# A vision-transformer block with eight experts: experts 0 and 1 dispatched and multiplied side by side

## The edit

Experts 0 and 1 are dispatched together. Their first chunks are as before. Their last 64 features are no longer produced twice: expert 0 writes them to partitions 0 to 63 and expert 1 to partitions 64 to 127 of the same piece of a bank, as column-tile pairs. VectorE brings them out with one instruction for both. The first product of the two takes its twelve wide matmuls first (expert 1, then 0) and then twelve of 64 rows in row-tile pairs, each with a piece of expert 0 and one of expert 1. ScalarE takes the halves in the order (0,0), (1,0), (0,1), (1,1), written (expert, half). The dispatch of expert 2 comes after the first product of experts 0 and 1, where it was ahead of it. The counts of the semaphores follow.

```diff
+HALVES = [(e, m) for m in range(2) for e in range(2)] + [(e, m) for e in range(2, E) for m in range(2)]
...
+            def dispatch_pair():
+                for e in range(2):
+                    pe.wait_ge(oh_ready, NT * (e + 1))
+                    for t in range(NT):
+                        ins = mm(bank[INTO[e]][:, 0:CAP], xs[:, t, 0:P], oh[:, e, t, :], start=(t == 0), stop=(t == NT - 1))
+                ins.then_inc(xb_acc, 1)
+                for t in range(NT):
+                    for e in range(2):
+                        ins = mm(bank[INTO[0]][e * LAST:(e + 1) * LAST, CAP:2 * CAP], xs[:, t, P:D], oh[:, e, t, :],
+                                 start=(t == 0), stop=(t == NT - 1), skip_group_check=True, tile_position=(0, e * LAST))
+                ins.then_inc(xb_acc, 1)
...
+            def hidden_pair():
+                def to(e, f):
+                    return bank[2 * e + f // (KF // 2)][:, f % (KF // 2) * CAP:(f % (KF // 2) + 1) * CAP]
+                for e in (1, 0):
+                    pe.wait_ge(xbT_ready, 2 - e)
+                    pe.wait_ge(in_fc[e], 16)
+                    for f in range(KF):
+                        mm(to(e, f), fcw[:, e, 0, f * P:(f + 1) * P], xbT[e][:, 0, :], start=(f % (KF // 2) == 0),
+                           stop=False, skip_group_check=True)
+                pe.wait_ge(xbT_ready, inputs_count(1))
+                for f in range(KF):
+                    for e in range(2):
+                        r = slice(e * LAST, (e + 1) * LAST)
+                        ins = mm(to(e, f), fcw[r, e, 1, f * P:(f + 1) * P], xbT[0][r, 1, :], start=False,
+                                 stop=(f % (KF // 2) == KF // 2 - 1), skip_group_check=True, tile_position=(e * LAST, 0))
+                        if f % (KF // 2) == KF // 2 - 1:
+                            ins.then_inc(fc_acc, 1)
...
-            dispatch(0)
-            dispatch(1)
-            pe.wait_ge(xbT_ready, 2)
+            dispatch_pair()
+            hidden_pair()
             dispatch(2)
-            hidden(0)
-            hidden(1)
             project(0)
             hidden(2)
...
-            for e in range(BY_MATMUL):
-                affine(e)
+            def affine_of_pair():
+                for e, c, at in ((1, 0, 0), (0, 0, 0), (0, 1, CAP)):
+                    dve.wait_ge(xb_acc, 2 - e)
+                    V.tensor_scalar(xbT[e][:, c, :], bank[INTO[e]][:, at:at + CAP], ppt[:, PP_LN + 2 * c:PP_LN + 2 * c + 1],
+                                    ppt[:, PP_LN + 2 * c + 1:PP_LN + 2 * c + 2], ALU.mult, ALU.add).then_inc(xbT_ready, 1)
+
+            affine_of_pair()
+            affine(2)
```

More of the change, by code:

```diff
@@ L117, in owners, with hidden_count, inputs_count @@
     return np.stack([np.full(P, e) for e in range(E)] + [e + p // REST for e in range(0, E, QUAD)], axis=1)
+def hidden_count(e, f):
+    return HALVES.index((e, f // (KF // 2))) * (KF // 2) + f % (KF // 2) + 1
+def inputs_count(e):
+    return 2 * max(e, 1) + 1
 def empty_slots():
@@ L530, in _, with gelu @@
                                      scale=(1.0, -1.0)[k]).then_inc(wgt_ready, 1)
[L531 to L542, removed]
+            def gelu(e, m):
+                act.wait_ge(fc_acc, HALVES.index((e, m)) + 1)
+                if e >= HB:
+                    act.wait_ge(pj_acc, QUAD + 1)
+                if e - HB >= QUAD:
+                    act.wait_ge(pj_acc, len(OUTPUTS))
+                for n in range(KF // 2):
+                    f = m * KF // 2 + n
+                    nc.scalar.activation(
+                        hid[:, e % HB, f, :], bank[2 * (e % 2) + m][:, n * CAP:(n + 1) * CAP], ACT.Gelu,
+                        bias=ppt[:, PP_FCB + e * KF + f:PP_FCB + e * KF + f + 1]).then_inc(hid_ready, 1)
+            for e, m in HALVES:
+                gelu(e, m)
         @block.tensor
@@ L813, in transpose_last_slots @@
                 ins.then_inc(rest_acc, 1)
+            def hidden_pair():
[15 more added lines that the diff above has]
+                            ins.then_inc(fc_acc, 1)
             def hidden(e):
-                pe.wait_ge(xbT_ready, 2 * (e + 1))
+                pe.wait_ge(xbT_ready, inputs_count(e))
                 if e >= BY_MATMUL:
@@ L819, in hidden @@
                 pe.wait_ge(in_fc[e], 16)
-                if e >= 2:
-                    pe.wait_ge(hid_ready, KF * (e - 1))
+                pe.wait_ge(hid_ready, hidden_count(e - 2, KF - 1))
                 def to(f):
@@ L844, in project @@
                 for f in range(KF):
-                    pe.wait_ge(hid_ready, KF * last_e + f + 1)
+                    pe.wait_ge(hid_ready, hidden_count(last_e, f))
                     if first_e == last_e:
@@ L873, in _ @@
             project(1)
-            pe.wait_ge(xbT_ready, 4)
+            pe.wait_ge(xbT_ready, inputs_count(1))
             transpose_slots(3)
-            pe.wait_ge(xbT_ready, 6)
+            pe.wait_ge(xbT_ready, inputs_count(2))
             transpose_last_slots(0)
             project(2)
-            pe.wait_ge(xbT_ready, 8)
+            pe.wait_ge(xbT_ready, inputs_count(3))
             transpose_slots(4)
@@ L886, in _ @@
             project(OUTPUTS.index((0, 3)))
-            pe.wait_ge(xbT_ready, 10)
+            pe.wait_ge(xbT_ready, inputs_count(4))
             transpose_slots(5)
@@ L893, in _ @@
             hidden(6)
-            pe.wait_ge(xbT_ready, 12)
+            pe.wait_ge(xbT_ready, inputs_count(5))
             transpose_slots(7)
```

## What the kernel has to compute

```python
xb = jnp.einsum('nec,nd->ecd', sec_mask, xf)                  # dispatch: tokens into the slots of each expert
h = gelu(jnp.einsum('ecd,edf->ecf', xb, fc_w) + fc_b)         # first product, 192 -> 768 features
out = jnp.einsum('ecf,efd->ecd', h, pj_w) + pj_b              # second product, 768 -> 192
y = jnp.einsum('nec,ecd->nd', cb_weight, out)                 # back to the tokens
```

## Baseline

| | |
|---|---|
| median of 3 runs (lowest, highest) | 138.09 us (138.06, 143.71) |
| the profiled execution's own time | 137.84 us |
| its span in the profile | 136.0 us |
| TensorE matmuls busy | 126.0 us (93% of the span) |
| VectorE busy | 62.6 us (46%) |
| ScalarE busy | 39.6 us (29%) |
| chain that ended last | TensorE 75%, VectorE 16% |
| granted TensorE clock | 0.999 |

### Profiler output for the unedited kernel

One profiled execution on the slowest core, in us unless ns is written; L12 is line 12 of the kernel. 1 busy time (PEld: TensorE's weight loads), 2 busy tenths in 40 slices (PEclk: granted clock), 3 DMA queues, 4 the chain that ended last, 5 costly groups with the idle time before them and its releaser, 6 DMA issues.

```text
span 136.0 us, 3373 instructions
## 1 busy us (share of the span) xinstructions
PE 126.0 (93%) x1429; PEld 96.8 (71%) x1429; DVE 62.6 (46%) x201; ACT 39.6 (29%) x98; POOL 26.0 (19%) x31
## 2 busy tenths in 40 slices
PE   6999599989999999998898799999999999999991
PEld 2799187455477667555464399888998888899880
DVE  2005847927812416867576872401460154261562
ACT  0041114771440051342622400261405501615000
POOL 0000400000895000000220077700007152020000
PEclk9999999999999999999999999999999999999999
DMA  4999989999500000000348999919301011003503
GB/s 98 357 297 353 234 310 412 411 467 400 195 0 5 5 2 5 5 5 0 137 149 268 414 422 388 396 57 180 104 0 57 30 36 58 0 0 116 150 0 116
DMA packets 11776, 22.57 MB, mean 166 GB/s; under 512 B 3057, under 2 KB 7842, under 8 KB 11730
## 3 DMA queue, kind: packets, MB, share of 16 engines
q1 hardware_dynamic: 9344, 19.25, 40.1%
q10 hardware_dynamic: 1698, 1.36, 3.5%
q0 software_dynamic: 720, 1.75, 3.5%
HBM read 19.43 MB, written 4.26 MB: 174 GB/s over the span
## 4 chain that ended last, share of the span: by engine, by line
PE 75%; DVE 16%; issue 2%; ACT 2%; POOL 2%; DVEq 0%; POOLq 0%; ACTq 0%
PE bank L847 12%; PE bank L827 10%; PE bank L553 8%; PE bank L832 6%; PE bank L659 6%; PE bank L794 5%; DVE conv L1000 4%; PE bank L576 4%; PE bank L676 4%; PE bank L852 3%; PE bank L667 2%; PE bank L858 2%; PE bank L745 2%; PE bank L597 2%; PE bank L734 2%
## 5 line engine op out<-in xcount | busy, mean ns | idle before, releaser
L540 ACT ACTIVATE hid<-bank,ppt 128x160 f32<-128x160 f32 x48 | 14.5, 401 | 33.4 <-PE bank L832 33.4
L553 PE MATMUL bank<-zeros 128*128 128x512 bf16 x77 | 22.1, 407 | 1.2 <-DVE zeros L975 1.2
L847 PE MATMUL bank<-pjw,hid 128*128 128x192 f32 x96 | 17.2, 330 | 0.0
L847 PEld LDWEIGHTS bank<-pjw,hid 128*128 128x128 f32 x96 | 15.4, 190 | 0.7 <-issue 0.7
L380 POOL TENSOR_TENSOR rstd<-ve,cst 128x2 f32<-128x2 f32 x6 | 4.3, 725 | 59.3 <-DVE ve L942 40.9
L1172 DVE TENSOR_TENSOR conv<-bank,pjb 128x192 f32<-128x192 f32 x10 | 3.6, 357 | 25.1 <-PE bank L847 23.2
L553 PEld LDWEIGHTS bank<-zeros 128*128 128x128 bf16 x77 | 7.2, 101 | 8.3 <-issue 1.9
L415 POOL DMA_INDIRECT choice_out<-conv,put x7 | 6.7, 958 | 26.8 <-DVE put L1152 13.6
L407 POOL DMA_INDIRECT slot_rows<-tokw,to_row x8 | 8.0, 997 | 9.7 <-DVE to_row L1119 7.6
L827 PE MATMUL bank<-ssm,fcw 128*128 128x160 f32 x60 | 9.2, 303 | 0.0
L827 PEld LDWEIGHTS bank<-ssm,fcw 128*128 128x128 f32 x60 | 8.4, 190 | 0.3 <-issue 0.3
(11 more groups left out here) (141 smaller groups left out, 186.4 us busy)
## 6 DMA issues: line engine op xcount, KB each, us to landing
fcw<-in_fc_w SPq DMA_DIRECT2D x8, 768.0 KB, 9.0
pjw<-in_pj_w SPq DMA_DIRECT2D x8, 576.0 KB, 10.9
pat<-in_patches SPq DMA_DIRECT2D x6, 256.0 KB, 4.5
slot_rows<-in_empty SPq DMA_DIRECT2D x1, 1300.0 KB, 16.2
pat<-slot_rows SPq DMA_DIRECT2D x7, 130.0 KB, 2.6
choice_out<-zeros SPq DMA_DIRECT2D x1, 768.0 KB, 17.5
pjb<-in_pj_b SPq DMA_DIRECT2D x1, 768.0 KB, 3.6
pat<-choice_out SPq DMA_DIRECT2D x4, 192.0 KB, 3.9
```

The source lines that it names most:

```text
L540: nc.scalar.activation(hid[:, e % HB, f, :], bank[2 * (e % 2) + m][:, n * CAP:(n + 1) * CAP], ACT.Gelu, bias=ppt[:, PP_FCB + e * KF + f:PP ...
L553: mm(to[:], zeros_b[:, 0:P], zeros_b[:], start=True, stop=True)
L847: ins = mm(to[:, 0:D], hid[:, first_e % HB, f, 0:P], pjw[:, first_e, f, :], start=(f == 0), stop=(f == KF - 1))
```

## Measured

New time over old: 0.9907, so faster.

| | before | after |
|---|---|---|
| median | 138.07 us (22 runs) | 136.93 us (22 runs) |
| ratio, 95% interval | | 0.9907 [0.9886, 0.9928] |
| the profiled execution's own time | 137.84 us | 136.66 us |
| its span | 136.0 us | 134.9 us |
| TensorE matmuls busy | 126.0 us | 124.8 us |

A forecast was written before the change was run, and what follows sets the result against it. TensorE's work was taken to bound the kernel from 77.98 to 132.07 us. Column pairs saving 0.9 to 1.1 us, nothing from the first product and no new wait gave 137.15 us, range 136.7 to 137.9.

The forecast's parts named there:

- TensorE bounds the time from the dispatch on, and what it saves reaches the end: From 77.98 to 132.07 us the waits are TensorE's alone; savings come off the end unless a new wait appears.
- Column tiles of 64 overlap as those of 32 do: Last chunks of experts 0 and 1: column tiles overlap almost wholly; pairs 0.141 to 0.170 us, eight 1.13 to 1.36.
- The column pairs save 0.9 to 1.1 us: Dispatch: 16 second-chunk records of experts 0 and 1, 2.26 us, become eight pairs of 1.13 to 1.36 us.
- 0.141 us for a wide record: Dispatch before the change: 48 records in 6.79 us, 0.141 us each; also the lower limit for a new pair.
- 0.170 us for a row pair: A row-tile pair of 160 columns takes 0.170 us; used as the upper limit for a new column pair.
- The first product keeps its matmuls, so it saves nothing: First product of experts 0 and 1: keeps 24 wide and 24 half-row records, nothing saved there.
- No new wait: After the dispatch starts: one-hots just in time (78.9 for 79.1 us), VectorE done before the pairs end at 81.4.
- near 85.5: ScalarE's Gelu on the first product's halves: can start near 85.5 us instead of 87.45.
- The way to a slower kernel, pairs of two experts that don't overlap: Column and row pairs: neither kind overlaps across experts; nothing saved, 12 row pairs cost 1.3 us more, 139.4 us.

## Afterwards

### Why the prediction was right in its sum and wrong in two of its terms

The kernel became 0.9% faster (136.93 us against 138.07 in the medians, ratio 0.9907 [0.9886, 0.9928]). The main cause is that TensorE, which has no wait from the start of the dispatch to its last matmul, has 1.14 us less to do between the start of the dispatch and the end of expert 0's second product: 13.29 us where it was 14.43. Eight of the dispatch's record times (8 x 0.136 = 1.09 us) are gone because two experts' 64-column matmuls run at the same time in two column tiles. Each change between the full array and a tiled shape (row or column tiles) costs 0.15 to 0.20 us beside that, and these changes come out nearly even: two are added around the column pairs (0.35 us), two are saved by merging the first products (0.40 us). With the column pairs alone this part of the program was 0.74 us shorter, with the merged first product alone 0.40.

- **TensorE bounds the time from the dispatch on, and what it saves reaches the end.** Right. The changed part is 1.14 us shorter, the last matmul ends 1.17 us earlier (130.90 against 132.07 us), and the time fell by 1.14 us in the medians.
- **Column tiles of 64 overlap as those of 32 do.** Right. Eight pairs took 1.24 us, within the 1.13 to 1.36 given: 0.136 us each, as long as one record alone, and 0.15 us once for entering the shape. With the same matmuls in one column tile the sixteen records took 2.32 us and the kernel was as slow as before (1.0005 [0.9986, 1.0024]).
- **The column pairs save 0.9 to 1.1 us.** This step failed: they save 0.74 us net. The sixteen wide records that they replace cost 2.17 us and the pairs 1.24, a saving of 0.93; but leaving the column-tiled shape costs another 0.20 us, which falls on the next, innocent group (3.46 us for 3.26), and the prediction had no term for it. It also took averages for steady prices. Its 0.141 us for a wide record shares out 0.27 us that the dispatch pays once at its start; without that the record costs 0.136. Its 0.170 us for a row pair is 0.135 and 0.20 once for each group. The trace of before already showed the charges in pieces: 1.02 us for twelve row records, 1.83 us for the wide matmuls behind them where they take 1.63 elsewhere, and at the end of the program 2.09 us for 48 records in four column tiles (12 x 0.163 = 1.95, and 0.14) with 1.84 us for the ten full records behind them (1.63, and 0.21).
- **The first product keeps its matmuls, so it saves nothing.** This step failed too: the same 24 wide and 24 half-row records save 0.40 us, as one run of row-tiled matmuls has replaced two. Split into two such runs again, with nothing else changed, they cost 0.40 us more; in five, 1.6 us more and a wait of 0.3. The two errors have opposite signs, and the forecast, 137.15 us, was 0.95 us below the kernel before, where 1.14 was measured. That it came so near is in part luck: at the measured prices its own terms, which allowed nothing for the merge, come to 0.74.
- **No new wait.** Right: TensorE's only wait from 76 us on is the 0.6 us ahead of the dispatch that was there before. Gelu started at 86.1 us and not near 85.5, as the changes of shape ahead of it delayed it; TensorE did not wait for it.
- **The way to a slower kernel, pairs of two experts that don't overlap.** It didn't happen: row pairs of one expert and of two take the same time, piece by piece (1.02 us for twelve records in both), and the column pairs of two experts overlapped.

The page "TensorEngine Tiling (Array Packing)" of the Trainium skill states under Key Properties that changing the tiling mode, not just the tile, drains TensorE. By this rule the number of changes of shape has a price of its own. The traces agree: 0.15 to 0.20 us a change, and nothing for going from tile to tile within a mode, where a pair took the 0.136 us of a single record.

### What to carry to other kernels

Where TensorE is the bound, count the runs of tiled matmuls as well as the matmuls: here each visit to a tiled shape cost 0.35 to 0.4 us, nearly as much as three wide records of 160 columns, and pays only if it saves more. Put all that share a shape together, also across independent problems, and alternate tiles within it. To find such a price in a trace, compare groups of the same matmuls that differ in length or in what stands ahead of them: 12 row-tiled records in 1.02 us and 24 in 1.83 give the steady rate and the fixed part at once.

### What the runs showed of the hardware

- A matmul of 160 f32 columns with 64-column weights is no cheaper than one with 128-column weights: 0.136 us a record in both, when nothing runs beside it.
- Entering the column-tiled shape (128x64) cost 0.15 us, leaving it 0.20; for the row-tiled shape (64x128) 0.20 each way. Ahead of the first weight load behind each of the changed kernel's four changes between the dispatch and expert 0's second product, weight loading was idle for 0.17 to 0.22 us.
- Eight records of one column tile followed in the program by eight of another took 1.83 us, about 0.5 us less than sixteen in one tile (2.32). The page "TensorE: Matmul & The Clock Gate" of the Trainium skill says in its Part 3 that matmuls start and end strictly in program order. By that the second tile's first record could not start before the first tile's eighth, at 82.65 us. It started at 82.25, with the first tile's fifth, so four records of each ran side by side; here the measurement decides. It is one trace of one order, and no run took it further.
